# Dealing the PSUM banks anew: three for the ring of dense units, two for the attention values

**Profiler page.** One profiled execution on the slowest core, in us unless ns is written; L12 is line 12 of the kernel. 1 busy time (PEld: TensorE's weight loads), 2 busy tenths in 40 slices (PEclk: granted clock), 3 DMA queues, 4 the chain that ended last, 5 costly groups with the idle time before them and its releaser, 6 DMA issues.

```text
span 1529.9 us, 37078 instructions; the slowest of 8 cores (1514.2 to 1529.9 us)
## 1 busy us (share of the span) xinstructions
PE 1273.2 (83%) x11833; PEld 854.0 (56%) x11833; DVE 933.6 (61%) x1900; ACT 673.8 (44%) x1163; POOL 874.1 (57%) x597
## 2 busy tenths in 40 slices
PE   3589889999889999899999899998554688888887
PEld 2366666766666666666666666666321344344443
DVE  2377777777777777777777777776721233333333
ACT  2456555566555565655565655564111111122211
POOL 4456666656666656666657666656322344555554
PEclk9799999999999999999999999999777899999999
DMA  9846766676666676666667666675489887999897
GB/s 161 169 122 181 201 170 172 180 183 186 191 172 173 182 178 193 181 175 170 185 183 195 174 172 174 180 187 149 117 242 270 212 159 131 171 173 164 159 165 127
DMA packets 215686, 268.85 MB, mean 176 GB/s; under 512 B 83094, under 2 KB 151750, under 8 KB 215504
## 3 DMA queue, kind: packets, MB, share of 16 engines
q1 hardware_dynamic: 179408, 168.86, 37.1%
q0 software_dynamic: 34768, 97.59, 34.5%
q10 hardware_dynamic: 1328, 0.04, 0.1%
HBM read 134.28 MB, written 123.21 MB: 168 GB/s over the span
## 4 chain that ended last, share of the span: by engine, by line
PE 64%; DMA 12%; issue 8%; DVE 6%; SPq 5%; POOL 4%; ACT 0%; DVEq 0%; POOLq 0%; another core or an unknown queue 0%; ACTq 0%
PE DB L600 14%; PE DB L542 14%; DMA Gr<-xslots,idg 8%; PE SB L614 7%; SPq L486 4%; PE DB L746 4%; PE DB L576 4%; PE TB L509 3%; PE DB L532 3%; PE DB L589 3%; PE SB L746 3%; PE AVT L631 3%; DMA bvB<-bup 3%; PE TB L522 2%; POOL out L372 2%
## 5 line engine op out<-in xcount | busy, mean ns | idle before, releaser
L289 POOL TENSOR_TENSOR XE<-PTc,M 128x1024 bf16<-128x1024 bf16 x128 | 249.8, 1968 | 336.3 <-DVE PTc L1001 336.3
L600 PE MATMUL DB<-WoutS,OST 128*128 128x512 bf16 x1024 | 267.1, 408 | 1.6 <-DVE OST L1009 1.6
L542 PE MATMUL DB<-xnT,WqS 128*128 128x256 bf16 x2048 | 250.1, 276 | 6.5 <-DMA WqS<-Wq 6.5
L372 POOL DMA_INDIRECT out<-Rr,ids x71 | 112.3, 1582 | 196.0 <-DVE ids L1196 170.5
L542 PEld LDWEIGHTS DB<-xnT,WqS 128*128 128x128 bf16 x2048 | 199.0, 99 | 32.8 <-issue 7.0
L746 PE MATMUL DB<-WeS,GTr 128*128 x752 | 181.2, 397 | 23.2 <-DMA WeS<-WeT 21.8
L1202 DVE TENSOR_SCALAR Rr<-DB,valid 128x512 f32<-128x512 f32 x94 | 70.6, 751 | 173.6 <-PE DB L746 160.7
L279 POOL TENSOR_TENSOR X<-X,boB 128x1024 f32<-128x1024 f32 x64 | 149.8, 2371 | 32.7 <-DMA bvB<-bup 32.2
L600 PEld LDWEIGHTS DB<-WoutS,OST 128*128 128x128 bf16 x1024 | 101.6, 104 | 118.8 <-issue 31.8
L272 POOL TENSOR_TENSOR LO<-XN,HI 128x1024 bf16<-128x1024 f32 x64 | 136.7, 2136 | 32.3 <-DVE XN L947 29.8
L840 ACT COPY SCb<-SB 32x256 f32<-32x256 f32 x256 | 93.1, 364 | 120.9 <-PE SB L614 118.7
(11 more groups left out here) (152 smaller groups left out, 2192.4 us busy)
## 6 DMA issues: line engine op xcount, KB each, us to landing
X<-x SPq DMA_DIRECT2D x32, 1024.0 KB, 5.8
out<-X SPq DMA_DIRECT2D x64, 512.0 KB, 3.6
WS<-ew POOLq DMA_DIRECT2D x64, 256.0 KB, 5.0
KX<-KS SPq DMA_DIRECT2D x128, 128.0 KB
QB<-QS SPq DMA_DIRECT2D x128, 128.0 KB
vrow<-VST SPq DMA_DIRECT2D x32, 512.0 KB, 2.8
V<-vrow SPq DMA_DIRECT2D x32, 512.0 KB, 7.6
WeT<-WT SPq DMA_DIRECT2D x32, 512.0 KB, 8.9
```

The costliest lines, as they stand in the source:

```text
L289: g.tensor_tensor(XE[q % 2][:, :].rearrange("p (s t) -> p s t", t=8), p3, m3, ALU.mult).then_inc(s_xe, 1)
L372: g.indirect_dma_start(out=out_d, out_offset=bass.IndirectOffsetOnAxis(ap=ids[:, j:j+1], axis=0), in_=Rr[j % 4][:, :], in_offset=None, com ...
L542: last = t.matmul(db[:, (c % 2)*TT:(c % 2)*TT+TT], WqS[:, kc*D+c*128:kc*D+(c+1)*128], xnT[i % 2][:, kc*TT:(kc+1)*TT], start=(kc == 0), sto ...
L600: last = t.matmul(db[:, :], OST[i % 2][:, c*TT+h*128:c*TT+(h+1)*128], WoutS[:, c*D+half*512:c*D+half*512+512], start=(c == 0), stop=(c == 7))
```

**Starting point.**

| what | before |
|---|---|
| median of 3 runs | 1532.57 us (1531.83 to 1574.72) |
| profiled execution: its own time | 1531.57 us |
| profiled execution: span of the slowest core (core 3) | 1529.9 us; the eight cores 1514.2 to 1529.9 |
| TensorE matmul busy | 1273.2 us, 83% |
| VectorE, ScalarE, GpSimd busy | 933.6, 673.8, 874.1 us |
| 100 to 1095 us, nearly all of the tile loop: TensorE busy, mean granted clock | 903.00 of 995 us, 0.97 |
| 1110 to 1530 us, the expert stage: the same | 315.61 of 420 us, 0.92 |
| the eight matmuls of one W unit at full clock | 1.89 to 1.91 us |

**Task.**

```python
x = L0_attn_x                                  # 16 x 4096 x 1024, float32
xn = _layernorm(x)
# attention: for each token, 16 heads attend to the 16 heads of the same token
q = xn @ Wq + bq
kv = (xn @ Wdown + bdown) @ Wup + bup          # latent of 256, then k and v of 64 for each head
q, k = apply_rope(q), apply_rope(k)
att = softmax(einsum('bthd,btgd->bthg', q, k) / sqrt(64))
attn = einsum('bthg,btgd->bthd', att, v).reshape(B, T, D) @ Wout + bout
# one of eight experts for each token
chosen = argmax(einsum('bsh,eh->bse', xn, gate_w))
ffn = xn + expert_w[chosen] @ xn
out = x + attn + ffn
```

**Modification.** The ring `DB` has three banks, so a unit waits for the eviction of the unit three places back in `ORDER`. `AVT` has two banks that take turns, so a group of attention values waits for the eviction of the group two back. The expert stage has the same number of banks in the same roles: the place of `DB[3]` is taken by the second `AVT` bank. The order of the work of each engine is the same.

```diff
-NBK = 4
+NBK = 3
...
-    AVT = ps("AVT", [128, 1024], BF16)
+    AVT = [ps(f"AVT{r}", [128, 1024], BF16) for r in range(2)]
...
-    AVB = AVT[:, :].bitcast(F32)
+    AVB = [AVT[r][:, :].bitcast(F32) for r in range(2)]
...
         def av(q):
-            if q:
-                t.wait_ge(s_avev, q)
-            av4 = AVB.rearrange("p (b c g t) -> p b g c t", b=2, c=8, g=4)
+            if q >= 2:
+                t.wait_ge(s_avev, q - 1)
+            av4 = AVB[q % 2].rearrange("p (b c g t) -> p b g c t", b=2, c=8, g=4)
...
-        SETS = [(SB[:, 0:512], SB[:, 512:1024]), (DB[0][:, :], DB[1][:, :]), (DB[2][:, :], DB[3][:, :])]
-        TBS = [TB, AVT]
+        SETS = [(SB[:, 0:512], SB[:, 512:1024]), (DB[0][:, :], DB[1][:, :]), (DB[2][:, :], AVB[1])]
+        TBS = [TB, AVT[0]]
...
         def av_evac(q):
-            v.tensor_copy(dst, AVB.rearrange("p (b c x) -> p b c x", b=2, c=8)).then_inc(s_avev, 1)
+            v.tensor_copy(dst, AVB[q % 2].rearrange("p (b c x) -> p b c x", b=2, c=8)).then_inc(s_avev, 1)
```

**Effect.** The edit cost 1.3% of the run time.

| what | before | after |
|---|---|---|
| median | 1534.9 us (4 runs) | 1555.84 us (4 runs) |
| ratio to before | | 1.0126, 95% interval 1.0071 to 1.0181 |
| profiled execution: span of the slowest core | 1529.9 us | 1550.5 us (core 1) |
| spans of the eight cores | 1514.2 to 1529.9 us | 1535.4 to 1550.5 us |
| TensorE matmul busy | 1273.2 us | 1268.7 us |

Runs in which the cores of one die had a clearly lower clock are left out of the ratio. The kernel became slower by 1.3%, and TensorE is not busier: the time is in waits. These are the waits of TensorE on the slowest core, core 1, after the change (line, releaser; total us, times, longest).

A forecast was written before the change was run, and what follows sets the result against it. The prediction took TensorE to set the pace in the tile loop. W2's loss of 0.2 to 1.0 us and 0.3 us of clock made 0.9 us in 31 tiles, +28 us: 1560 us, range 1538 to 1592 us.

The forecast's parts named there:

- the wait of Q2: Tile loop: Q2 waits for the gate unit's bank, 2.12 us new against 0.22 us gone at K3, 1.9 us a tile.
- the wait that the second value bank takes away: Tile loop: the second value group no longer needs the first group's eviction; the order's sum is -2.2 + 1.9 us.
- the start of W2: Tile loop: W2 needs Q3's bank, freed late by VectorE, so it starts at 716.2 to 717.0 instead of 716.00.
- VectorE's score work: Tile loop: Q2's delay pushes this work, and the first value eviction behind it, back by up to 1.9 us.
- the clock's term: Tile loop: a stop before Q2 puts a slow stretch on K3, the scores and Q3; 0.3 us more a tile.
- the order's term: Tile loop: the loss from W2 waiting for Q3's bank, 0.2 to 1.0 us a tile.
- The way to the other side: Tile loop: Q3's bank freed in time, clock falls no longer; 0.3 and about 0.7 us back; 1501 us; over 2% faster: 0.04.

**Why the prediction was right on the time, and where it missed.**

The forecast was 1560 us, slower, with a range of 1538 to 1592 us; 1555.84 us were measured, 20.9 us more than the 1534.9 us of before where 28 us were forecast.

**The main cause.** With three banks in the ring, the third query unit, Q2, has to wait for the bank of the gate unit, until VectorE ends its routing steps; that is 56 us of waits, 1.87 us in each of 30 tiles. Behind Q2 come the second scores, their compaction and VectorE's softmax, and on them hang the second pair of expanded probabilities (GpSimd's `XE`), which TensorE needs for the third group of attention values. Shown by two runs: the old kernel with four ring banks and this one wait added took 1562.76 us (ratio 1.0165, 1.0120 to 1.0209), so that the wait alone is enough for the whole loss; and the changed kernel with the gate unit in the score bank, free of this wait, took 1530.63 us (ratio 0.9979, 0.9953 to 1.0006), so that nothing of the loss is left.

**Right: the wait of Q2.** Forecast as 2.12 us of new waiting less 0.22 us of old in front of K3, the unit behind Q2, and measured as 1.87 us a tile, with K3's old wait gone.

**Right: the wait that the second value bank takes away gives nothing back.** The forecast set 2.2 us a tile against it in TensorE's order, but then let VectorE's eviction of Q3, the last query unit, hold W2, the third output unit. Of this the rows show the wait: the second value group starts at once, and W2 waits 0.45 us for that eviction. The run with the short ring and only one value bank took 1552.01 us (ratio 1.0137, against 1.0126 with two). In the old kernel too it was slack. With two value banks and the gate unit in the score bank, W2 stood 2.29 us for Q3's eviction instead; with the rank unit in the score bank as well, TensorE stood 3.40 us for the expansion, and a tile at full clock took 32.28 us as before the change. The Trainium skill, on the page "Perfetto Trace Analysis" under "Optimization Strategy", says that the same gap repeating on the engine that should be saturated can mean that there is not enough SBUF or PSUM for the next tile. The trace agrees that the gap was one of a bank, 67.8 us in 32 waits, but giving that bank did not shorten the tile.

**Missed: what ends the tile.** The forecast took TensorE's order for what sets the pace, placed the loss at the start of W2 (0.2 to 1.0 us late) and counted it as lost. W2 is not late: it starts 13.06 us after W1, the second output unit, where before it was 13.13 us. The wait of V1, the second V unit, for the rank unit's bank, 46.4 us and the second largest of the new ones, was not foreseen at all. It costs next to nothing of its own: with four ring banks and only Q2's wait added, the same time stood as a wait for the expansion right behind it (55.9 us on one core), and the median tile was 32.86 to 32.93 us against 32.94 to 32.97. The step that should have been followed is from the late softmax to the expansion. The transpose that releases the expansion starts 0.62 us later, relative to W1, than before (14.69 against 14.07 us), and the mean of the tiles at full clock is 32.97 us instead of 32.28, so 0.69 us longer. The 0.6 us in the middle of the forecast's range was the right size in the wrong place, and that is luck.

**Missed: why 1.87 us of waiting cost only 0.69 us.** The forecast had the wait push back VectorE's score work, and the value eviction behind it, by up to 1.9 us. The second scores did start 1.64 us later, but the eviction only 0.19 us (11.53 against 11.34 us after W1). One instruction between them, VectorE's subtraction of the maximum, became 1.15 us shorter, 0.43 instead of 1.58 us, since it no longer starts beside GpSimd's `LO`. It took 1.58 or 1.59 us in the three kernels in which Q2 does not wait and 0.43 us in the three in which it does. That GpSimd's instruction held it back is read from these timelines; no run moved that instruction alone.

**Missed: the clock's term.** The forecast added 0.3 us a tile for slow stretches. What the clock costs in a tile is the mean of all tiles less the mean of those at full clock: 32.61 less 32.28, 0.33 us, before, and 33.28 less 32.97, 0.31 us, after. So the added term is about nothing instead of 0.3 us. With the order's term at 0.69 instead of 0.6 us, this makes up the 7 us by which the forecast was too high. What did come is another form of the same cost. Before, 12 to 14 of 30 tiles on a core were clean and under 32.5 us long; the others, most with W2 at 3 us or more instead of 1.9, were 0.6 us longer in the mean, because part of the fall ran in the slack ahead of the expansion. After, 20 to 25 of 30 are clean, but 4 to 8 on each core have an exposed fall and lose 1.6 to 2 us. Two such places after the change on core 3, W3 and Q2, which take 1.9 us at full clock:

```profile
594.65 3.52 PE L600 MATMUL DB<-WoutS,OST 128*128 128x512 bf16 x8
...
649.00 3.44 PE L542 MATMUL DB<-xnT,WqS 128*128 128x256 bf16 x16 [1.85 <-DVE OH L1033]
```

**The way to the other side did not come.** It asked that VectorE have slack to free Q3's bank in time, and gave 1501 us. VectorE frees it 0.45 us late, and the kernel with both gate and rank unit in the score bank, in which hardly a ring wait is left, shows that the chain over VectorE and GpSimd would have held the tile at some 32.25 us in any case. Against the mean of 32.61 us before, that leaves 0.36 us a tile, an estimated 11 us, to gain and not 31.

**What to carry to other kernels.**

A bank taken from a ring is paid at the unit whose wait moves one place forward in the order: write down for each unit which eviction it now needs, when that ends, and what the unit itself feeds. Here the unit that feeds the chain that ends the tile (Q2) cost, and the one beside it (V1) did not. The largest wait in the view of waits is no measure of a gain: ask which wait would end last if it were gone, here the one for the expansion, and follow the chain of the other engines from there. When waits are moved, compare the lengths of whole tiles, their median and their slow ones apart, since the sums of waits (87 us gone, the expansion's among them, and 117 us new) leave 30 us where the time grew by 21.

**What the runs showed of the hardware.**

That a removed wait can make a kernel slower through TensorE's clock was not expected. With the gate and rank units both in the score bank, TensorE had one wait of 3.40 us a tile in place of shorter ones, and in the two stretches of 3 us behind it the granted clock was 0.75 and 0.68; a mean of 1.00 stood before and after. The clock was at the lower of its two levels for 3.47 us of a tile in the mean. The kernel took 1567.01 us against 1530.63 us with the gate unit alone in the score bank, and TensorE's busy time rose from 1273.1 to 1293.8 us for the same instructions. In the changed kernel, whose waits are 1.9, 0.5 and 1.5 us with work between them, the mean clock over the tile loop was higher than before the change, 0.98 to 0.99 against 0.97: 0.94 us of a tile at the lower level against 2.05 us. The Trainium skill, on the page "TensorE: Matmul & The Clock Gate" in Part 1, says that the array runs at 1.2 or 2.4 GHz by how busy it has been. The trace agrees: eight matmuls of one W unit take 1.89 us or, inside a fall, up to 3.5 us, and the clock records of the kernels before and after hold only the values 1.00 and 0.50. The granted clocks in between are means over stretches that hold both. One more value, 0.81, stood for 160 us on two cores in the tile loop of the kernel with four ring banks and Q2's wait; why is not known.

How much a fall costs depends on where it lands. On W2 before the change it took 1.3 to 1.5 us and lengthened the tile by 0.6 us, as a wait of 1.0 us for the expansion vanished in the same tile; on W3 after the change, with no wait behind it in the tile, it lengthened it by all of its 1.6 us and more.

GpSimd seems to hold VectorE up in this kernel, though no run moved one of the two instructions alone. VectorE's float32 subtraction of two operands in SBUF took 0.43 us alone; started while GpSimd's two-operand subtraction ran, it ended 0.28 us behind GpSimd's instruction in each of the 240 cases of the kernel before, at 1.58 us as a rule. So a delay on one engine can give time back on another, and here it gave back 1.15 us of the 1.64 by which the scores came late.
